# Quantising the mixer state token by token on transposed data, with two PSUM areas joined

## The edit

The state is brought to tokens on the partitions before it is quantised. TensorE transposes the 8 tiles of one half of the tokens (`i` = 0 or 1) to the joined area `two`, now 1024 columns in two banks; VectorE takes the maximum over 1024 contiguous elements in PSUM and computes the scale of each token as one column; ScalarE multiplies by this scale and adds the rounding constant, writing to `yf`, which is laid over `rp`. TensorE transposes this back to channels, again in `two`, and ScalarE subtracts the constant and writes `yq`. The strided maximum, the diagonal, the product with ones, and VectorE's multiply and round fall away. `one` is now the first half of `two`, which adds waits between the steps that use it, and the two halves of the output product lie in different banks of `two`, so that the second doesn't wait until the first is read. In the pass, TensorE has the transposes of the two halves behind the two halves of `B_OUT`, and the transposes back ahead of the two halves of `C_OUT`.

```diff
-        amy, diagy = tiles(area["amy"], 2), tiles(area["diagy"], TT)
+        yf = [area["rp"].rearrange("p (c t) -> p c t", c=KI)[:, 4 * i:4 * i + 4, 1:T + 1] for i in range(TT)]
...
-        one = ps("one", [P, D])
-        two = ps("two", [P, D])
+        two = ps("two", [P, INNER])
+        one = two[:, 0:D]
...
+            def y_rounded(b, i):
+
+                wait(act, m3_done, b, 4 * i + 3)
+                s.activation(yf[i], two[:].rearrange("p (c t) -> p c t", c=KI // 2), ACT.Identity, scale=s3[:, i:i + 1], bias=rnd[:, 0:1]).then_inc(yf_done.sem, 1)
+
+            def y_channels(b, i):
+
+                wait(act, two_full, b, 3 + i)
+                s.activation(yq[:, :, i * P:(i + 1) * P], two[:].rearrange("p (c t) -> p c t", c=KI), ACT.Identity,
+                             bias=rnd[:, 1:2]).then_inc(yq_done.sem, 1)
...
                 at(softplus, b + 1, 0)
                 at(x_squares, b + 2)
                 at(softplus, b + 1, 1)
+                at(y_rounded, b, 0)
                 at(x2_high, b - 1)
                 at(gelu, b - 1, 0)
+                at(y_rounded, b, 1)
+                at(y_channels, b, 0)
                 at(alpha, b + 1, 0)
+                at(y_channels, b, 1)
                 at(alpha, b + 1, 1)
                 at(gelu, b - 1, 1)
...
-                        wait(dve, yq_done, b - 1)
+                        wait(dve, two_full, b - 1, 2)
...
-            def y_maximum(b, half):
-                wait(dve, sy_done, b, half + 1)
-                t.tensor_reduce(amy[:, half], cy[:, 4 * half:4 * half + 4].rearrange("p c t -> p t c"), axis=AX.X,
-                                op=ALU.max, apply_absolute_value=True).then_inc(ay_done.sem, 1)
-
-            def y_scales(b):
-                wait(dve, two_full, b, 1)
-                t.tensor_reduce(m3, two[:].rearrange("p (t c) -> p t c", t=TT), axis=AX.X, op=ALU.max).then_inc(m3_done.sem, 1)
-                wait(dve, m3_done, b, 1)
-                t.tensor_scalar(r3, m3, EPS, 1.0 / QMAX8, ALU.max, ALU.mult).then_inc(m3_done.sem, 1)
-                wait(dve, m3_done, b, 2)
-                t.reciprocal(s3, r3).then_inc(m3_done.sem, 1)
-                t.tensor_scalar(rw, r3, ws["out"], None, ALU.mult).then_inc(m3_done.sem, 1)
-                wait(dve, m3_done, b, 4)
-                for i in range(TT):
-                    t.tensor_scalar(diagy[:, i], ident[:], s3[:, i:i + 1], None, ALU.mult).then_inc(dg3_done.sem, 1)
-
-            def y_quantised(b):
-                wait(dve, two_full, b, 2)
-                for k in range(2):
-                    s = cy[:, 4 * k:4 * k + 4]
-                    t.tensor_tensor(s, s, rows_of(two[:, 0:T], 4), ALU.mult).then_inc(ys_done.sem, 1)
-                for k in range(2):
-                    s = cy[:, 4 * k:4 * k + 4]
-                    wait(dve, ys_done, b, k + 1)
-                    t.tensor_scalar(yq[:, 4 * k:4 * k + 4], s, ROUND, ROUND, ALU.add, ALU.subtract).then_inc(yq_done.sem, 1)
+            def y_scales(b, i):
+                m, r, q, w = (a[:, i:i + 1] for a in (m3, r3, s3, rw))
+                wait(dve, two_full, b, 1 + i)
+                t.tensor_reduce(m, two[:], axis=AX.X, op=ALU.max, apply_absolute_value=True).then_inc(m3_done.sem, 1)
+                wait(dve, m3_done, b, 4 * i + 1)
+                t.tensor_scalar(r, m, EPS, 1.0 / QMAX8, ALU.max, ALU.mult).then_inc(m3_done.sem, 1)
+                wait(dve, m3_done, b, 4 * i + 2)
+                t.reciprocal(q, r).then_inc(m3_done.sem, 1)
+                t.tensor_scalar(w, r, ws["out"], None, ALU.mult).then_inc(m3_done.sem, 1)
...
-                    wait(dve, two_full, b, 3 + i)
-                    t.scalar_tensor_tensor(xr[:, i], two[:], rw[:, i:i + 1], xr[:, i], ALU.mult, ALU.add)\
+                    wait(dve, two_full, b, 5 + i)
+                    if i == 0:
+                        wait(dve, m3_done, b)
+                    t.scalar_tensor_tensor(xr[:, i], two[:, i * D:(i + 1) * D], rw[:, i:i + 1], xr[:, i], ALU.mult, ALU.add)\
                         .then_inc(out_read.sem, 1)
...
                 at(mixed, b - 1)
                 at(product_out, b + 1, B_OUT, 0)
-                at(y_scales, b)
+                at(y_scales, b, 0)
                 at(mixed_norm, b - 1)
                 at(x_maximum, b + 2)
                 at(x2_low, b - 1)
-                at(y_quantised, b)
                 at(product_out, b + 1, B_OUT, 1)
+                at(y_scales, b, 1)
                 at(dt_a, b + 1, 0)
...
                 at(product_out, b + 2, DT_OUT, 0)
-                at(y_maximum, b + 1, 0)
-                at(y_maximum, b + 1, 1)
                 at(product_out, b + 2, DT_OUT, 1)
...
+                if not isinstance(b, int) or b >= 2:
+                    wait(pe, yq_done, b - 2)
...
+                if not isinstance(b, int) or b >= 2:
+                    wait(pe, out_read, b - 2)
...
-            def y_scales(b):
-                wait(pe, out_read, b - 1)
-                maxima(b, ay_done, amy, two, two_full)
-                wait(pe, dg3_done, b)
-                t.matmul(two[:, 0:T], ones[:], area["diagy"], start=True, stop=True).then_inc(two_full.sem, 1)
+            def y_tokens(b, i):
+                if i == 0:
+                    n = min(b + 1, B - 1) if isinstance(b, int) else b + 1
+                    wait(pe, out_read, b - 1)
+                    wait(pe, qs_done, n)
+                    wait(pe, rb_done, n)
+                    wait(pe, sy_done, b)
+                else:
+                    wait(pe, yf_done, b, i)
+                for k in range(KI):
+                    last = t.transpose(two[:, k * P:(k + 1) * P], cy[:, k, i * P:(i + 1) * P], ident[:])
+                last.then_inc(two_full.sem, 1)
+
+            def y_channels(b, i):
+                if i == 0:
+                    wait(pe, yf_done, b)
+                else:
+                    wait(pe, yq_done, b, i)
+                for k in range(KI):
+                    last = t.transpose(two[:, k * P:(k + 1) * P], yf[i][:, k // 2, (k % 2) * P:(k % 2 + 1) * P], ident[:])
+                last.then_inc(two_full.sem, 1)
 
             def mixer_out(b):
                 wait(pe, yq_done, b)
+                if not isinstance(b, int) or b + 2 < B:
+                    wait(pe, r1_done, b + 2)
                 if isinstance(b, int) and b == 0:
                     pe.wait_ge(tern_done.sem, 2 * (before["out"] + count["out"]))
                 for i in range(TT):
-                    if i:
-                        wait(pe, out_read, b, i)
                     for k in range(KI):
-                        last = t.matmul(two[:], yq[:, k, i * P:(i + 1) * P], wo[:, k], start=(k == 0), stop=(k == KI - 1))
+                        last = t.matmul(two[:, i * D:(i + 1) * D], yq[:, k, i * P:(i + 1) * P], wo[:, k], start=(k == 0), stop=(k == KI - 1))
                     last.then_inc(two_full.sem, 1)
 
...
                 at(average_back, b - 1)
                 at(products, b + 1, B_OUT, 0)
-                at(y_scales, b)
+                at(y_tokens, b, 0)
                 at(x2_transposed, b - 1)
                 at(products, b + 1, B_OUT, 1)
+                at(y_tokens, b, 1)
                 at(ffn, b - 1, 0)
+                at(y_channels, b, 0)
                 at(products, b + 1, C_OUT, 0)
                 at(ffn, b - 1, 1)
+                at(y_channels, b, 1)
                 at(products, b + 1, C_OUT, 1)
                 at(ffn, b - 1, 2)
```

More of the change, by code:

```diff
@@ L117, in build @@
             ("rp", KI * (T + 1)), ("u", KI * T), ("am", 2 * T),
-            ("al", KI * T), ("c", KI * T), ("yq", KI * T // 2), ("amy", 2 * T), ("diagy", TT * P),
+            ("al", KI * T), ("c", KI * T), ("yq", KI * T // 2),
             ("v", KD * T), ("ek", KD * T), ("ekv", KD * T), ("sa", KD * (T + 1)), ("sb", KD * (T + 1)),
@@ L212, in build @@
         onx_full, one_full = sig("onx_full", 2), sig("one_full", 2)
-        two_full, out_read = sig("two_full", 4), sig("out_read", TT)
+        two_full, out_read = sig("two_full", 6), sig("out_read", TT)
         xqt_done, r1_done = sig("xqt_done"), sig("r1_done")
@@ L232, in build @@
         pm_done, hs_done, tc_done = sig("pm_done", 2), sig("hs_done", 2), sig("tc_done", 2)
-        yy_done, sy_done, ay_done = sig("yy_done", 2), sig("sy_done", 2), sig("ay_done", 2)
-        m3_done, dg3_done = sig("m3_done", 4), sig("dg3_done", 2)
-        ys_done, yq_done = sig("ys_done", 2), sig("yq_done", 2)
+        yy_done, sy_done = sig("yy_done", 2), sig("sy_done", 2)
+        m3_done = sig("m3_done", 4 * TT)
+        yf_done, yq_done = sig("yf_done", TT), sig("yq_done", TT)
         xr2_done = sig("xr2_done")
@@ L787, in prologue @@
                 softplus(1, 1)
+                y_rounded(0, 0)
                 x_squares(2)
+                y_rounded(0, 1)
+                y_channels(0, 0)
                 alpha(1, 0)
+                y_channels(0, 1)
                 alpha(1, 1)
@@ L1228, in prologue @@
```

(15 more changed lines are left out.)

## The program it belongs to

```python
def bitlinear(x, W, act_bits=8):
    ws = jnp.mean(jnp.abs(W)) + EPS
    Wq = jnp.clip(jnp.round(W / ws), -1.0, 1.0) * ws
    Qb = 2.0 ** (act_bits - 1) - 1.0
    s = Qb / jnp.clip(jnp.max(jnp.abs(x), axis=-1, keepdims=True), EPS, None)
    xq = jnp.clip(jnp.round(x * s), -Qb - 1.0, Qb) / s
    return jnp.einsum('btd,od->bto', xq, Wq)
...
y = hseq * jnp.tanh(c_t)
y = jax.nn.silu(y)
out = bitlinear(y, out_proj_w)          # (tokens, 1024) -> (tokens, 512)
return residual + out
```

## Baseline

| | before |
|---|---|
| median of 3 runs | 1220.38 us (1219.65 to 1220.54) |
| span of the profiled execution | 1219.2 us |
| busy VectorE (DVE) | 1003.0 us, 82% |
| busy TensorE (PE) | 614.6 us, 50% |
| busy ScalarE (ACT) | 520.4 us, 43% |
| busy GpSimd (POOL) | 514.9 us, 42% |
| share of the chain that ended last | DVE 55%, PE 18%, issue 15%, POOL 7%, ACT 3% |

### Its profile

How to read it: one execution, slowest core, us unless ns; L and a number is a source line. 1 busy time by engine, 2 the same in 40 slices (tenths; PEclk the granted TensorE clock), 3 DMA queues, 4 the chain that set the end, 5 groups by cost and what they waited for, 6 DMA issues and landing times.

```text
span 1219.2 us, 11703 instructions
## 1 busy us (share of the span) xinstructions
PE 614.6 (50%) x3834; PEld 426.5 (35%) x3834; DVE 1003.0 (82%) x1381; ACT 520.4 (43%) x708; POOL 514.9 (42%) x399
## 2 busy tenths in 40 slices
PE   0310531213615873677467557765774586292900
PEld 0100421112404651454255336434542463261600
DVE  2869888969999989998999899899989997725054
ACT  6250523134126453555256345436543544352533
POOL 2544247143244465346435633553554336342411
PEclk9855775566857886798678868877887789596955
DMA  9403211001000200010020001000100010014026
GB/s 365 170 0 138 87 70 69 0 1 52 1 0 1 70 1 17 28 43 1 17 70 1 0 19 69 0 0 17 52 0 17 0 52 1 34 36 169 4 77 216
DMA packets 18397, 59.84 MB, mean 49 GB/s; under 512 B 1713, under 2 KB 1713, under 8 KB 15281
## 3 DMA queue, kind: packets, MB, share of 16 engines
q1 hardware_dynamic: 18352, 59.29, 13.2%
HBM read 46.70 MB, written 12.58 MB: 49 GB/s over the span
## 4 chain that ended last, share of the span: by engine, by line
DVE 55%; PE 18%; issue 15%; POOL 7%; ACT 3%; DMA 1%; DVEq 0%; SPq 0%; POOLq 0%; ACTq 0%
DVE work L983 5%; PE big L1364 5%; DVE work L1030 4%; PE pair L1478 4%; DVE work L1055 4%; PE hid L1468 3%; DVE work L1138 3%; DVE work L1036 3%; POOL work L453 2%; DVE work L1044 2%; DVE work L1014 2%; PE two L1427 2%; DVE work L1064 2%; DVE work L1082 2%; DVE work L897 2%
## 5 line engine op out<-in xcount | busy, mean ns | idle before, releaser
L1364 PE MATMUL big<-work,w_dt 128*128 128x256 bf16 x512 | 94.6, 371 | 128.7 <-DVE work L1014 93.4
L505 POOL TENSOR_SCALAR work<-work,sc 128x512 f32<-128x512 f32 x64 | 63.2, 988 | 205.0 <-ACT work L757 204.8
L1364 PE MATMUL big<-work,w_x 128*128 128x256 bf16 x1024 | 131.6, 293 | 14.0 <-issue 10.5
L1478 PE MATMUL pair<-w_late,work 128*128 128x512 f16 x512 | 125.2, 391 | 3.7 <-POOL work L507 3.7
L1468 PE MATMUL hid<-work,w_late 128*128 128x256 f16 x1024 | 123.3, 274 | 5.9 <-ACT work L749 2.8
L1364 PEld LDWEIGHTS big<-work,w_dt 128*128 128x128 fp8e4 x512 | 66.6, 132 | 158.6 <-issue 134.6
L1364 PEld LDWEIGHTS big<-work,w_x 128*128 128x128 fp8e4 x1024 | 107.3, 106 | 35.6 <-issue 16.5
L1468 PEld LDWEIGHTS hid<-work,w_late 128*128 128x128 f16 x1024 | 100.1, 98 | 28.9 <-ACT work L749 4.5
L749 ACT ACTIVATE work<-hid,pk,sc 128x256 f32<-128x256 f32 x128 | 70.3, 563 | 60.1 <-PE hid L1468 57.1
L983 DVE SCALAR_TENSOR_TENSOR work<-work,pk 128x256 f32<-128x256 f32 x128 | 81.0, 700 | 0.8 <-POOL work L483 0.8
L507 POOL TENSOR_TENSOR work<-work 128x512 f16<-128x512 f32 x64 | 79.2, 1237 | 5.3
(11 more groups left out here) (195 smaller groups left out, 1625.2 us busy)
## 6 DMA issues: line engine op xcount, KB each, us to landing
work<-x SPq DMA_DIRECT2D x16, 512.0 KB, 5.7
work<-w SPq DMA_DIRECT2D x8, 1024.0 KB, 4.8
work<-wx SPq DMA_DIRECT2D x7, 1024.0 KB, 23.7
w_late<-wdt SPq DMA_DIRECT2D x4, 1024.0 KB, 14.1
work<-ctxt SPq DMA_DIRECT2D x8, 512.0 KB, 4.0
x_dram<-work SPq DMA_DIRECT2D x8, 512.0 KB, 3.0
y_dram<-work SPq DMA_DIRECT2D x16, 256.0 KB, 2.0
work<-x_dram SPq DMA_DIRECT2D x8, 512.0 KB, 5.9
```

What stands on the lines that cost most here:

```text
L505: g.tensor_scalar(h[:, o], h[:, o], hscale, 0.0, ALU.mult, ALU.add).then_inc(hs2_done.sem, 1)
L1364: last = t.matmul(big[use % NB][:, j], w[:, k, n0 + j * P:n0 + (j + 1) * P], rhs[:, k], start=(k == 0), stop=(k == kn - 1))
L1478: last = t.matmul(pair[i][:], part_[:, o, i * P:(i + 1) * P], w2v[:, m], start=(m == 0 and n == 0), stop=(m == KH - 1 and n == 1))
```

## On the chip

The kernel now needs 2.0% more time.

The changed kernel takes 1243.62 us (median of 4 runs, 1241.83 to 1245.42) against 1220.02 us of the kernel before on the same chip: a ratio of 1.0197, 95% interval 1.0182 to 1.0213. It is slower by 23.6 us.

What follows compares the result with a forecast made beforehand. VectorE, nearly always busy, was taken as tied to TensorE through the `big` banks. Gains of 2.6 us against costs of 3.4 gave +0.8 us a pass, some +6 over 8, less about 3 in setup: 1223.5 us, range 1196 to 1238.

Steps and rivals of the forecast that it cites:

- Removing VectorE's maxima, multiply and round: VectorE at `DT_OUT` and `B_OUT`: the maxima fill a wait, 0.3 us a pass gained; scaling and rounding, 1.4 us gained.
- about 3 us in the setup: Setup, where VectorE has no such wait for TensorE: about 3 us saved.
- The second scale step: Directly behind `B_OUT`: waiting for its transposes 0.3 us, the reduction 1.2 us, small operations about 1.2 us, as added cost.
- The small operations: Second scale step behind `B_OUT`: its small scale operations on VectorE were put at about 1.2 us.
- the price of the way back: ScalarE's four new passes stand ahead of the exponentials, so the second inverse prefix waits about 0.7 us.
- a later GELU: ScalarE: GELU was to come some 6 us later, behind the new passes.
- The output product without the gap between its halves: Output product: of the 4 us that VectorE waits there per batch, about 0.9 us should go.

## Review

### Why the prediction was wrong

The forecast was slower by 3 us in the likeliest case, with a range up to 1238 us; the kernel is slower by 23.6 us, at 1243.62 us. The direction came out, as the likelier of two nearly even chances (0.45 for slower, 0.39 for faster); the price of the new dependence was missed.

**The main cause.** The transposes back to channels stand in TensorE's list ahead of the first half of `C_OUT`, the last of the three products that VectorE reads from the `big` banks, and wait there for a round trip: maximum and scale of the second half of the tokens on VectorE, rounding on ScalarE behind two GELU passes. The product, the exponentials and VectorE's reads wait behind them. With the way back left out, the changed kernel took 1215.06 us, 28.6 us less, and 5.0 us less than the kernel before. With all the work kept and only that product put ahead of the transposes back it took 1227.33 us, 16.3 us less; with only ScalarE's rounding put ahead of the GELU passes 1232.66 us, 11.0 us less. TensorE's waits ahead of the transposes back were 33.1 us in the changed kernel, 12.8 with the product first and 23.1 with the rounding first. So most of the loss comes from the order, not from the amount of work.

**Removing VectorE's maxima, multiply and round brings almost nothing: right, and more so than forecast.** The prediction took them for work that fills waits for the product banks, and counted 0.3 us a pass at `DT_OUT` and 1.4 us at `B_OUT`, 13.6 us over 8 batches, and about 3 us in the setup ahead of the passes. With this work taken out of the kernel before, and nothing added, VectorE was busy 57.8 us less and the time fell by 4.9 us (1215.13 us), 2.3 us of it in the setup; the waits for the product banks rose by 34.8 us. In the pass that was read, the gain at `B_OUT` was 1.2 us, nearly as counted, but only 0.3 us of it was left at the convolution steps of the same pass. So the 16.6 us in the sum should have been about 5.

**The second scale step costs 1.7 us a pass, 1 us less than forecast.** Its reduction takes 1.22 us and the three small operations 0.5 us of busy time, and the reductions wait for their transposes 0.4 us in the whole span. The small operations had been put at 1.2 us. In the kernel before their means were 597, 166 and 1557 ns, but there the last of them, on two elements of a partition, took 2.23 us while GpSimd's 2.34 us operation, begun 0.13 us earlier, ran, as the timeline of the kernel before shows:

```profile
511.02 2.34 POOL L490 TENSOR_TENSOR work<-work 128x1024 f32<-128x1024 f32 x1
511.07 0.17 DVE L1091 RECIPROCAL sm<-sm 128x2 f32<-128x2 f32 x1
511.15 2.23 DVE L1092 TENSOR_SCALAR sm<-sm,sc 128x2 f32<-128x2 f32 x1
```

After the change the same operation, now on one element, takes 0.20 us although GpSimd's runs beside it, and the norm behind it takes the stall: its mean went from 542 to 993 ns. The Trainium skill, "SBUF — State Buffer", "Who interferes with whom", says that VectorE's `tensor_scalar` and GpSimd can need one pair of ports, which the one that issues first holds for its whole instruction. The trace agrees: the operation ended 0.02 us after GpSimd's, and its like took 0.21 us in the last pass, where GpSimd had only a 0.69 us operation on two elements beside it. So what such a stall adds to a row can't be booked as saved with the row.

**The step that failed: the price of the way back, with nothing for the wait ahead of `C_OUT`.** The sum gave the way back 0.7 us a pass, 5.6 us in all, for the second inverse prefix waiting behind ScalarE's new passes, and named a later GELU without a price. The way back cost 28.6 us. The wait that was priced came out near, at 0.94 us a pass; in the setup it was 6.7 us once, of which 3.5 stay without the way back. What had no term is TensorE itself waiting in its list: 12.04 us in the setup, then 2.50 to 3.69 us in every pass, 33.1 us in all. Without the way back the sum comes to 2.2 us faster (23.8 us of gains, 21.6 of costs), and that kernel was 5.0 us faster. That this part came near was partly luck, since the removed work brought some 12 us less than was counted and the second scale step cost some 8 us less.

How much of TensorE's wait reaches VectorE differs from pass to pass. The reads of the first half of `C_OUT` waited 0.22, 1.81, 7.39, 6.21, 6.21 and 0.23 us in six successive passes, 22.1 us. What hides this wait is the step between the two products on VectorE, eight operations that scale the decay. In the three passes where they took 5.9 us, running beside GpSimd's operations, the waits were 0.22, 1.81 and 0.23 us; in the three where they took 2.7 us, 7.39, 6.21 and 6.21. A hidden wait is no gain: the passes with 1.81 us and with 6.21 us of it lasted 119.5 us alike. The pass of the kernel before that the prediction's timeline came from was of the first kind: there they took 6.74 us, and in four of its six passes 2.7 to 3.0 us. One pass stood for all, and it was a kind one. Part of the long wait is TensorE's clock: in the stretch of that product from 891.4 to 896.8 us, behind a wait of 3.69 us, the granted clock was 0.68 of full speed, so partly at the lower of its two levels, and the product took 5.32 us; with the product ahead the clock was 1.00 over it, and it took 3.66 us.

**The output product without the gap between its halves: right in kind, lost in the last pass.** The wait for the second half fell from 2.0 to 0.9 us a pass, 1.1 us where 0.9 had been counted. But in the last pass, where little other work is left, VectorE waited 19.25 us for the first half instead of 9.35; without the way back it waited 13.02. The sum over the span went from 32.0 to 30.2 us.

**The joining of the two areas was not a cause that shows.** TensorE's waits where one area serves several steps are 1.3 us (the input's transposes behind ScalarE's second pass) and 2.6 us (the transposes to tokens behind the first pass) in the whole span. It wasn't tried with two separate areas.

**What stays open.** With the first product of `C_OUT` ahead the kernel is still 7.3 us above the kernel before. In the profiled executions its five passes take 574.9 us against 576.8, so this lies in the setup (+2.9 us) and behind the passes (+5.7 us). It is the way back there: without it the setup takes 371.9 us instead of 374.7, the stretch behind the passes 267.0 instead of 276.3, and the five passes are hardly shorter, 574.2 us. In the last pass VectorE waits 13.02 us for the output product without the way back and 19.34 with it. No run split it further, into TensorE's transposes and ScalarE's second pass.

### What to carry to other kernels

Before a step is moved off the busiest engine, ask what that engine will do instead: here 57.8 us of its work were worth 4.9 us, and 34.8 us came back as waits for the product banks, which were not full earlier. A chain over three engines that is needed late (here some 20 us later) must not stand in an in-order list ahead of work that is needed now; put the ready product first, and the chain behind it. And read the slack that is to hide a wait from several passes, taking the shortest: a stall in the pass that happens to be read looks like slack.

### What was not expected of the hardware

Passes of very different VectorE work have the same length. The stretch of one pass in the kernel before (start and end, length; busy us and instructions of TensorE, weight loads, VectorE, ScalarE, GpSimd; granted clock, DMA share, GB/s):

```profile
832.50:948.60 116.10, 75.24 (x478) 52.51 (x478) 108.85 (x151) 55.89 (x74) 55.40 (x44) 0.79 0.05 18
```

One with the first product of `C_OUT` ahead of the transposes back:

```profile
833.50:949.50 116.00, 78.66 (x504) 55.27 (x504) 101.07 (x147) 60.00 (x78) 53.78 (x44) 0.81 0.05 18
```

One of the changed kernel without the way back:

```profile
830.00:946.10 116.10, 77.11 (x488) 53.87 (x488) 102.17 (x148) 58.14 (x76) 54.36 (x44) 0.81 0.05 18
```

One of the kernel before without the maxima, multiply and round on VectorE:

```profile
825.80:941.90 116.10, 75.94 (x478) 52.95 (x478) 102.17 (x146) 55.86 (x74) 54.91 (x44) 0.79 0.05 18
```

VectorE is busy 108.85 us in one and 101 to 102 in the others, and all last 116.0 or 116.1 us. The changed kernel's pass lasts 119.5. It is no floor, as an earlier pass of the last of these kernels shows:

```profile
596.30:709.90 113.60, 72.37 (x478) 51.16 (x478) 102.03 (x145) 55.87 (x74) 54.91 (x44) 0.83 0.07 24
```

It is 2.5 us shorter with VectorE as busy, and its granted clock is 0.83 where the later pass has 0.79. In all four passes of 116 us VectorE waits for the FFN's last product near the end of the pass (0.8 to 1.3 us a pass), and TensorE's granted clock is below full speed for part of every pass, so TensorE may give back what VectorE gains. No run here tested that. What was measured is that a gain of about 1 us at `B_OUT` left the length of that pass unchanged.
